# Running maxima of a graph attention layer on 128 partitions, with chunk tables, one more group gathered ahead and four accumulation banks

**Profiler page.** How to read it: one execution, slowest core, us unless ns; L and a number is a source line. 1 busy time by engine, 2 the same in 40 slices (tenths; PEclk the granted TensorE clock), 3 DMA queues, 4 the chain that set the end, 5 groups by cost and what they waited for, 6 DMA issues and landing times. The chain is left out here.

```text
span 3126.0 us, 74943 instructions
## 1 busy us (share of the span) xinstructions
PE 2864.9 (92%) x21342; PEld 2372.5 (76%) x21343; DVE 2634.9 (84%) x4799; ACT 1699.5 (54%) x5754; POOL 1614.5 (52%) x1721
## 2 busy tenths in 40 slices
PE   8996599998999999999999999999499999999999
PEld 6565477777777777777777777777388888888899
DVE  5676699998999998899999999999687777777776
ACT  6552256665666666666666666666443333333343
POOL 3777677777777777777777777775000000000000
PEclk9998799999999999999999999999699999999999
DMA  8678867776677767676767767775210000000000
GB/s 317 214 252 301 308 199 209 201 207 197 203 217 208 204 206 199 199 211 200 210 200 200 209 200 216 205 209 151 85 55 22 21 22 21 22 21 18 18 23 11
DMA packets 275739, 499.69 MB, mean 160 GB/s; under 512 B 80615, under 2 KB 177410, under 8 KB 268816
## 3 DMA queue, kind: packets, MB, share of 16 engines
q0 software_dynamic: 85264, 282.10, 31.1%
q1 hardware_dynamic: 190336, 215.88, 21.5%
HBM read 410.22 MB, written 87.57 MB: 159 GB/s over the span
## 5 line engine op out<-in xcount | busy, mean ns | idle before, releaser
L946 POOL DMA_INDIRECT gat<-scratch_table,idx x1356 | 1307.3, 964 | 419.1 <-issue 409.1
L1344 PE MATMUL ps_s<-msg,oh 128*128 128x272 f32 x3992 | 1023.6, 405 | 105.9 <-ACT tmp L1015 56.0
L1344 PEld LDWEIGHTS ps_s<-msg,oh 128*128 128x128 f32 x3992 | 738.5, 192 | 253.8 <-ACT tmp L1015 106.7
L1024 ACT ACTIVATE acc<-acc,sc 128x33 f32<-128x33 f32 x2000 | 458.8, 340 | 221.0 <-DVE acc L1138 219.3
L1635 ACT ACTIVATE h<-ps_h,fsh,fsc 128x512 f32<-128x512 f32 (+1 forms) x416 | 291.1, 751 | 507.8 <-PE ps_h L1849 507.8
L1151 DVE TENSOR_TENSOR msg<-gat,ps_m 128x2048 f32<-128x2048 f32 x250 | 558.7, 2276 | 0.5 <-ACT ps_m L1030 0.5
L1588 POOL DMA_DIRECT2D out<-y x13 | 9.9, 758 | 896.7 <-DVE y L1803 896.7
L1015 ACT ACTIVATE tmp<-ps_s,sc 128x33 f32<-128x33 f32 x2000 | 386.7, 305 | 17.2
L1004 ACT CAST oh<-ps_o 128x1024 f32<-128x1024 bf16 x250 | 259.3, 1037 | 141.5 <-PE ps_o L1281 131.4
L1678 DVE CAST h_hi<-h 128x1024 fp32r<-128x1024 f32 (+1 forms) x208 | 137.3, 660 | 200.7 <-ACT h L1635 200.5
L1164 DVE TENSOR_TENSOR_SCAN runm<-penr,ps_e 16x1024 f32<-16x1024 bf16 x125 | 284.3, 2274 | 12.8
(11 more groups left out here) (222 smaller groups left out, 5133.0 us busy)
## 6 DMA issues: line engine op xcount, KB each, us to landing
d16r<-scratch_dst SPq DMA_DIRECT2D x250, 256.0 KB
scratch_acc<-acc SPq DMA_DIRECT2D x250, 136.0 KB
scratch_ahead<-stage SPq DMA_DIRECT2D x26, 1152.0 KB, 5.1
gat<-scratch_ahead POOLq DMA_DIRECT2D x26, 1152.0 KB
edge<-in_edge SPq DMA_DIRECT2D x250, 88.0 KB
gat<-scratch_table,idx POOLq DMA_INDIRECT x1356
scratch_table<-stage POOLq DMA_DIRECT2D x49, 144.0 KB, 5.2
xq<-in_xT SPq DMA_DIRECT2D x7, 896.0 KB, 10.5
```

What stands on the lines that cost most here:

```text
L946: pool.indirect_dma_start(out=gat[:, s, c, :], out_offset=None, in_=scr["table_rows"], in_offset=bass.IndirectOffsetOnAxis(ap=rows[:, at:a ...
L1024: act.mul(acc[:, new, cols], acc[:, old, cols], sc[:, j, 0, h:h + 1]).then_inc(scaled, 1)
L1344: last = pe.matmul(ps_s[j][:, 0:SUMS], oh[:, s, j, c, :], msg[:, 2 * (s % 2) + j, c, :], start=(c == 0), stop=(c == n - 1), skip_group_che ...
```

**Starting point.**

| what | value |
|---|---|
| time, median of 3 runs | 3121.2 us (3118.81 to 3121.29) |
| the profiled execution: its time, its span | 3127.9 us, 3126.0 us |
| mean granted TensorE clock | 0.974 |
| busy over the span: TensorE, VectorE, ScalarE, GpSimd | 92%, 84%, 54%, 52% |
| busy from 400 to 2000 us, of 1600 us: TensorE, VectorE, ScalarE, GpSimd | 1481.5, 1503.6, 1029.1, 1214.0 us |
| busy from 2180 us to the end, of 946 us: the same | 895.4, 701.4, 373.8, 11.2 us |

**Computes.**

```python
feat_src = (feat @ W_n).reshape(N, H, D)
left = jnp.einsum('eht,et->eh', el[src], mask)
right = jnp.einsum('eht,et->eh', er[dst], mask)
e = (left + right + em_e) / 3.0
e = jnp.where(e > 0, e, NEG_SLOPE * e)
e_max = jax.ops.segment_max(e, dst, num_segments=N)
e_exp = jnp.exp(e - e_max[dst])
e_sum = jax.ops.segment_sum(e_exp, dst, num_segments=N)
a = e_exp / e_sum[dst]
msg = feat_src[src] * a[:, :, None]
rst = jax.ops.segment_sum(msg, dst, num_segments=N)
...
x = x + rst + mix(xn)            # mix: linear attention over the nodes
x = x + ffn(_layernorm(x))       # ffn: 8 experts, weighted by a softmax
```

**Patch.**

- Running maxima: the logits of a pair are turned so that 128 rows (2 visits x 8 heads x 8 chunks) hold 128 edges each. A scan forward and one backward run inside the chunks; two 32-column transposes on VectorE bring the chunks' ends into rows, two short scans run across chunks, a third transpose turns them back, and two more operations join them to the chunks. Nine VectorE operations take the place of two. TensorE turns logits and maxima with one transpose each in place of eight.
- The penalties that the scans read come from a wider table (`tabs`, 448 values per chunk), made on VectorE partly during the last projections and partly after them, and loaded per visit onto 64 rows in place of 8.
- The node table is stored in pairs of tiles (25 stores in place of 49). The target terms (`er_f`) are computed in the later projection in place of the first one.
- 27 groups are gathered ahead in place of 26.
- The sums have four PSUM banks in place of two, so a pair's sums wait for the merge of the pair two steps back.
- The last four pairs run in another order: `last_steps` covers four pairs in place of two, and TensorE turns the maxima earlier in them.

The diff, cut to its core:

```diff
...
+JHC = 2 * H * C
+Q = 32
+TB = 3 * P + 2 * Q
+TP = P
+TR = 2 * C
+TN = TR * P
...
-PRE = 26
+PRE = 27
...
+            early.enter_context(nc.sbuf_tensor("clear", [P, CLEAR, D], F32))
+            d_ext = early.enter_context(nc.sbuf_tensor("d_ext", [TP, TN + 2], I32))
+            d16 = early.enter_context(nc.sbuf_tensor("d16", [TP, TN], U16))
+            tabs = early.enter_context(nc.sbuf_tensor("tabs", [TP, TR, TB], BF16))
...
-            sp.wait_ge(derived, 2)
-            sp.dma_start(scr["pen"][0:EP].rearrange("(p n) -> p n", p=P), pen[:, :]).then_inc(stored, 16)
-            sp.dma_start(scr["pen"][EP:EP + 1].rearrange("(p n) -> p n", p=1), pen[0:1, 0:1]).then_inc(stored, 16)
+            sp.dma_start(scr["dst16"].rearrange("(p n) -> p n", p=TP), d16[:, :]).then_inc(stored, 16)
...
+            sp.wait_ge(derived, 2)
+            sp.dma_start(scr["tabs"].rearrange("(p g) c n -> p (g c) n", g=2), tabs[:, :, :]).then_inc(stored, 16)
...
-            tiles(pool, (store_table, 0), unrolled=True)
+            def store_table(n):
+
+                t, m = 2 * n, min(2, NT - 2 * n)
+                pool.wait_ge(trow_ok, t + m)
+                if n >= XB:
+                    pool.wait_ge(table_out[n % XB], 16 * (n // XB))
+                pool.dma_start(scr["table"][t:t + m].rearrange("a p c -> p a c"), trow[:, t % XR:t % XR + m, :]) \
+                    .then_inc(table_out[n % XB], 16)
+
+            for n in range(TPAIRS):
+                store_table(n)
             pool.wait_ge(late_in, 16 * 4)
...
 
-            act.wait_ge(stored, 16 * STORED)
             act.wait_ge(made, READY)
 
             def keep(t, s):
...
                         rstd_x[:, row_of(t)]).then_inc(kept, 1)
+                act.mul(flat(er_f, t), ps_v[s][:, D:ROW], rstd_x[:, row_of(t)]).then_inc(kept, 1)
 
             def exp_q(t, s):
                 act.wait_ge(qsub, t + 1)
                 settle(act)
                 act.activation(flat(xq, t), flat(xq, t), ACT.Exp).then_inc(qexp, 1)
 
-            tiles(act, (keep, 0), (exp_q, 1))
+            tiles(act, (keep, 0), (exp_q, 1), between=lambda: act.wait_ge(stored, 16 * STORED))
 
...
 
             def run_starts():
-                dve.tensor_tensor(starts[:, :], d_lin[:, :], dp_lin[:, :], ALU.not_equal).then_inc(step, 1)
+                dve.tensor_tensor(tabs[:, :, START], own, d_ext[:, 0:TN].rearrange("p (r n) -> p r n", n=P),
+                                  ALU.not_equal).then_inc(tabled, 1)
+
+            def apart_before():
+
+                dve.tensor_tensor(tabs[:, :, CUM], own, d_ext[:, 0:TN:P].unsqueeze(2).broadcast_to([TP, TR, P]),
+                                  ALU.not_equal).then_inc(tabled, 1)
+                dve.wait_ge(tabled, 2)
+                dve.memset(tabs[:, 0:TR:C, CUM], 1.0).then_inc(tabled, 1)
+
+            def apart_after():
+
+                dve.tensor_tensor(tabs[:, :, CUMB], own, d_ext[:, P + 1:TN + 2:P].unsqueeze(2).broadcast_to([TP, TR, P]),
+                                  ALU.not_equal).then_inc(tabled, 1)
+                dve.wait_ge(tabled, 4)
+                dve.memset(tabs[:, C - 1:TR:C, CUMB], 1.0).then_inc(tabled, 1)
+
+            def chunk_rows():
+
+                dve.wait_ge(tabled, 5)
+                for g in range(2):
+                    rows = slice(g * C, g * C + C)
+                    for to, of in ((NEXT, P - 1), (BACK, 2 * P)):
+                        dve.tensor_copy(tabs[:, rows, to:to + Q].rearrange("p c (a n) -> p c a n", n=C),
+                                        tabs[:, rows, of].unsqueeze(1).unsqueeze(1).broadcast_to([TP, C, Q // C, C])) \
+                            .then_inc(tabled, 1)
 
             def penalties():
-                dve.wait_ge(step, 8)
-                dve.tensor_scalar(pen[:, :], starts[:, :], NEG, None, ALU.mult).then_inc(derived, 1)
+                dve.wait_ge(tabled, 9)
+                dve.tensor_scalar(tabs[:, :, :], tabs[:, :, :], NEG, None, ALU.mult).then_inc(derived, 1)
 
             def visit_rows():
...
-                    last = pe.matmul(ps_row[t % 4][:, 0:D + 2 * HT], part(xq, t, k), wcat[:, k, :],
+                    last = pe.matmul(ps_row[t % 4][:, 0:ROW], part(xq, t, k), wcat[:, k, 0:ROW],
                                      start=(k == 0), stop=(k == KD - 1))
...
                              .broadcast_to([P, GE])).then_inc(in_[s], 16)
-                sp.dma_start(penr[H * j:H * j + H, s, :], scr["pen"][row_of(g * GE, GE + 1)].rearrange("(a n) -> a n", a=1)
-                             .broadcast_to([H, GE + 1])).then_inc(in_[s], 16)
+                sp.dma_start(tabr[C * H * j:C * H * (j + 1), s, :],
+                             scr["tabs"][row_of(g), :, :].broadcast_to([H, C, TB])).then_inc(in_[s], 16)
                 sp.dma_start(er3[:, s, j, :], scr["er"][:, row_of(t), :].rearrange("p a c -> p (a c)")).then_inc(in_[s], 16)
 
...
+            BACK_SCANNED, ENDS_TURNED, CARRIES_SCANNED, CARRIES_TURNED, JOINED_BEFORE = 1, 3, 5, 6, 7
+
             def scans(k, s):
+                crossed = k * JOINED_BEFORE
                 dve.wait_ge(eT_ps, k + 1)
-                dve.tensor_tensor_scan(ps_e[0:2 * H, 0:GE], penr[:, s, 0:GE], ps_e[0:2 * H, 0:GE], NEG,
+                dve.tensor_tensor_scan(ps_e[:, 1, :], tabr[:, s, P:2 * P], ps_e[:, 0, :], NEG,
                                        ALU.add, ALU.max).then_inc(runf_ok, 1)
+                dve.wait_ge(runf_ok, k + 1)
+                dve.tensor_tensor_scan(ps_e[:, 2, ::-1], tabr[:, s, 2 * P:P:-1], ps_e[:, 1, ::-1], NEG,
+                                       ALU.add, ALU.max).then_inc(crossing, 1)
+                dve.wait_ge(crossing, crossed + BACK_SCANNED)
+                for i, at in enumerate((0, P - Q)):
+                    dve.transpose(edges_of[:, i * Q:i * Q + Q], ps_e[:, 2, at:at + Q]).then_inc(crossing, 1)
+                dve.wait_ge(crossing, crossed + ENDS_TURNED)
+                dve.tensor_tensor_scan(carry[:, 1:Q], tabr[:, s, 3 * P:3 * P + Q - 1], edges_of[:, Q:2 * Q - 1], NEG,
+                                       ALU.add, ALU.max).then_inc(crossing, 1)
+                dve.tensor_tensor_scan(carry[:, 2 * Q - 2:Q - 1:-1], tabr[:, s, TB - 1:TB - Q:-1], edges_of[:, Q - 1:0:-1],
+                                       NEG, ALU.add, ALU.max).then_inc(crossing, 1)
+                dve.wait_ge(crossing, crossed + CARRIES_SCANNED)
+                dve.transpose(carried[:, :], carry[:, :]).then_inc(crossing, 1)
+                dve.wait_ge(crossing, crossed + CARRIES_TURNED)
+                dve.scalar_tensor_tensor(ps_e[:, 3, :], tabr[:, s, 0:P], carried[:, Q - 1:Q], ps_e[:, 2, :],
+                                         ALU.add, ALU.max).then_inc(crossing, 1)
                 if not known(k, 1):
                     dve.wait_ge(m_ps, k)
-                dve.wait_ge(runf_ok, k + 1)
-                dve.tensor_tensor_scan(runm[:, ::-1], penr[:, s, GE:0:-1], ps_e[0:2 * H, GE - 1::-1], NEG,
-                                       ALU.add, ALU.max).then_inc(runm_ok, 1)
+                dve.wait_ge(crossing, crossed + JOINED_BEFORE)
+                dve.scalar_tensor_tensor(runm[:, :], tabr[:, s, 2 * P:3 * P], carried[:, Q:Q + 1], ps_e[:, 3, :],
+                                         ALU.add, ALU.max).then_inc(runm_ok, 1)
...
             def last_steps(k, s, q, w, q1):
 
 
-                if k == K - 1:
-                    join(k - 2, q, 0)
                 scans(k, s)
                 at = [slot_of(k, j) for j in range(2)]
                 dve.wait_ge(runm_ok, k + 1)
-                if k == K - 2:
-                    join(k - 2, q, 0)
-                    differences(k, s)
-                    merge(w, q1)
-                    join(k - 2, q, 1)
-                else:
-                    join(k - 2, q, 1)
-                    merge(w, q1)
-                    differences(k, s)
+                join(k - 2, q, 0)
+                if k + 2 < K:
+                    select(k + 2, (s + 2) % SLOTS)
+                    run_ends(k + 2, (s + 2) % SLOTS)
+                differences(k, s)
+                join(k - 2, q, 1)
                 messages(k, s, 0, at[0])
+                merge(w, q1)
                 messages(k, s, 1, at[1])
-                if k == K - 2:
+                if k + 1 < K:
                     logits(k + 1, (s + 1) % SLOTS)
                     over_terms(k + 1)
                     leak(k + 1)
@@ -1225,7 +1286,7 @@
                 merging = not (known(k, 1) or isinstance(k, int) and k > K)
                 choosing = not (isinstance(k, int) and k + 2 >= K)
                 w, q1 = k - 1, 1 - q
-                if isinstance(k, int) and K - 2 <= k < K:
+                if isinstance(k, int) and K - SLOTS <= k < K:
...
             def turn_logits(k, s):
                 pe.wait_ge(e_ok, k + 1)
                 if not known(k, 1):
-                    pe.wait_ge(runm_ok, k)
-                for c in range(C):
```

(73 more changed lines are left out.)

96 lines of the change are left out of this document (46 added, 50 removed).

**Estimate beforehand.** The prediction took GpSimd to set the edge stage's pace, with VectorE keeping up narrowly. Its terms, -9 + 2 - 2 - 6 = -15 us, gave 3106 us, between 3092 and 3117.

**After the run.** New time over old: 1.0079, so slower.

The changed kernel takes 3145.2 us (median of 4 runs, 3143.3 to 3150.4), the kernel before 3121.2 us (median of 4, 3118.8 to 3124.4): a ratio of 1.0079, 95% interval 1.0064 to 1.0094. It is 24 us slower; 15 us less were forecast.

A forecast was written before the change was run, and what follows sets the result against it.

The forecast's parts named there:

- The shorter scans save about 1.5 to 2 us of VectorE a pair: Edge stage, VectorE: nine new steps take about 3 us in place of 4.55; most of the saving is not gained.
- GpSimd alone sets the pace: Edge stage: GpSimd's gathers at 1.25 us a transfer set the pace; VectorE keeps up narrowly at 14.1 us per pair.
- One more group ahead: 8 gathers, 10 us, leave the edge stage for one load of 1 us; the same gathers join the node stage's stream.
- the +2: Node stage: 10 us more gathers, offset by a start about 5 us sooner and a few us behind the stream.
- GpSimd's own waits: Edge stage: of GpSimd's waits for anything else, about 10 us of 1780, perhaps 2 us go.
- The last steps save 6 us: Last gather to last join, 40 us before: shorter scans and the new order take 6 us of them.
- The strongest way to the other side: VectorE, edge stage: nine dependent steps at 5.3 us in place of 4.55 add some 90 us, 3210 us; slower: chance 0.05.

**Why the prediction was wrong.**

The forecast was 3106 us, faster by 15; the kernel takes 3145.2, slower by 24. The main cause is three costs that the sum had with the wrong sign or not at all: wide loads of penalties at each visit, a new order of the last four pairs, and one more group gathered ahead. Four steps lead from the kernel before to the kernel after, each measured as a kernel of its own:

- Giving 27 groups alone to the kernel before: 3126.2 us, 4.8 us more.
- From there to the changed kernel with the old order of the last steps and with penalties loaded for the first four pairs only, so that later pairs use the wrong ones: 3122.5 us, 3.7 us less. This step holds all that was not separated: the short scans, the four banks, the changes in the node stage, and the kernel before's own loads of 16 KB a visit, which are gone too.
- The wide loads of penalties, 56 KB a visit: 3135.1 us, 12.6 us more.
- The new order of the last four pairs: 3145.2 us, 10 us more.

The four add up to the 24 us because they are steps from one end to the other; the sum proves nothing further.

- **The shorter scans save about 1.5 to 2 us of VectorE a pair, and most of it is not gained.** Right, but GpSimd's pace was not the only reason. The nine operations are busy 2.5 us a pair in place of 4.55, and gathers left GpSimd at the same rate, 157 in 200 us in both kernels. VectorE's waits for source terms rose from 27 to 135 us. A further 158 us, in place of 24.5, stand ahead of the joins, where VectorE reads two slot numbers into registers; before, the second long scan, of 2.27 us, ran meanwhile. By the traces, then, 1.3 of the 2.0 us a pair came back as the time of these reads, in VectorE itself.
- **GpSimd alone sets the pace.** Only half right, and the error counted. With 180 us of gathers taken off GpSimd, the changed kernel gained 47 us and the kernel before 40, in one run each. Beside the gathers' 14.1 us a pair lay VectorE's own 14.1 us before the change, and 13.7 to 13.9 us after it, with VectorE waiting for TensorE's source terms. With those moved ahead of the sums on TensorE and the gathers still relieved, the pairs took 13.4 to 13.8 us, and VectorE hardly waited for another engine, 0.5 us a pair. So a gather saved was not a microsecond saved.
- **One more group ahead: -9 us in the edge stage, +2 in the node stage.** This failed at both ends. In the kernel before, 27 groups shortened the stream of gathers by 16.1 us but the edge stage by 4.7, the rest being handed to the stretch behind the last gather, and the first gather came 6.7 us later. Two parts of the +2 were right: the gathers ahead did start 3.9 us sooner with the whole change (74.2 in place of 78.1 us), and their stream had some 3 us of slack behind it. The size of the stream was not: it took 286.9 us in place of 271.3, 15.6 us more where 10 were charged, so that the edge stage began 8.8 us later. In the kernel before with 27 groups it took 280.5 us, 9.2 more. What lengthens it by the other 6 us after the change was not isolated.
- **GpSimd's own waits: -2 us.** This failed too. Its waits for earlier gathers to land went from 8.2 to 15.5 us.
- **The last steps save 6 us.** This failed, with its sign. Behind the last gather there were 61.0 us in place of 41.4. I counted the shorter scans and did not follow the new order through the queues. It forms the next pair's logits after both messages, so TensorE waits 6 us for them, and it puts TensorE's other work between the scans and the maxima; the pairs take 19.6 us in place of 14.1. With the old order put back the kernel took 3135.1 us; with the new order on the last two pairs only, 3135.5 us, so it is the first two of the four that cost. With the old order the stretch is still 48.3 us, and in the kernel before with 27 groups 52.8 us, so part of its growth goes with the group ahead and not with the order.
- **What the sum left out.** The penalties come in 56 KB in place of 16 KB a visit, and I had no term for it. It is the largest part: without nearly all of these loads the kernel took 3122.5 us in place of 3135.1. How they cost this (the packets in the engines, or SyncE's queue, where one such load takes 0.68 us to issue) was not taken apart, and the price of 56 KB against 16 KB was not run by itself.
- **The strongest way to the other side** was that nine dependent steps would cost VectorE 5.3 us a pair. It did not come about: they cost 2.5 us of busy time, and 2.7 us from the start of the first to the end of the last. The kernel became slower on other ways.

One more thing stays open. The granted clock of TensorE after the change was 0.97 in place of 0.99 from about 450 to 2000 us, in a stage where TensorE has less to do (1320.5 us in place of 1433.2), and what that costs was not isolated. It was 0.98 in the changed kernel with nearly no loads of penalties, which took 3122.5 us.

**What to carry to other kernels.**

When two engines each fill a stage, and a third limit is a ring through both, making one operation shorter only shows the next limit: add up each engine, and follow the ring from messages to sums to logits, before counting a saving. A long operation can also cover work that the profile does not count as busy, such as register reads; shortened, it lets that work come to light, and a timeline of one pair shows it. Work that is moved out of a stage must be charged in full where it goes, unless a row shows an idle stretch that will hold it, and a stream that ends earlier gains only what the stage behind it can follow. A special order of the last steps is worth a timeline of one step: what forms the next step's inputs must come ahead of the long operation, as it does in the steady loop. And data prepared wider to suit an engine is loaded wider at each visit, which needs a term of its own in the sum.

**What the runs showed of the hardware.**

A scan on VectorE is dear by column: 2275 ns for 1,024 columns on 16 rows and 422 ns for 128 columns on 128 rows. By these two, it is 2.07 ns a column and a fixed part of 0.16 us, an estimate that takes the number of rows to be without effect. The messages' multiplication takes 2276 ns for 2,048 columns, 1.11 ns a column. The Trainium skill, "DVE: opcode table, instruction layouts, handler registers and perf-mode slots", section "Datapath and trigger behaviour", says that the built-in scan program runs at half throughput. By that rule, these rows agree: 2.07 is 1.9 times 1.11.

Reads of two values into VectorE's registers took 1.3 us a pair in both kernels. Under a scan of 2.27 us they cost nothing that can be seen (the join came 0.21 us behind the scan); behind an operation of 0.35 us the join came 1.3 us later.

I had not expected that loads on another queue would count at a mean DMA share near 0.7: taking away 3% of the bytes and 7% of the packets, in a stage paced by gathers, gave 12.6 us of 3135.
